# Two heads per turn in the attention loop, and row quantisation moved from a diagonal matmul to ScalarE

### What does this kernel compute?

```python
x = x + layernorm(attn(layernorm(x), Wq, Wk, Wv, Wo))   # 16 heads of 64, window |i-j| <= 128,
                                                        # token 0 sees all and is seen by all
x = x + layernorm(ffn(layernorm(x), w_gate, w_up, w_down))

def act_quant(x):                                  # per token, 8 bits
    s = 127.0 / clip(max(abs(x), -1), 1e-5)
    return clip(round(x * s), -128, 127) / s
def bitlinear(x, w):
    return act_quant(x) @ weight_quant(w).T        # weights to -1, 0, 1 times one scale
def ffn(x):
    return bitlinear(silu(bitlinear(x, w_gate)) * bitlinear(x, w_up), w_down)   # inner width 4096
```

### What was edited?

Phase A: for the blocks with one group per head, heads go two at a time. TensorE's order becomes the scores of heads 2p and 2p+1, then A times V of heads 2p-2 and 2p-1.

Phase B: a tile's whole hidden row block is scaled and rounded ahead of the transposes by two ScalarE activations of 128x2048 into a new buffer `uh` (fp16, value plus 1536). The transposing matmuls read `uh` against a fixed fp16 identity, and ScalarE evacuates each group with one activation (minus 1536) in place of two. The diagonal matrix and its VectorE instruction go. `uh` is one buffer for both tiles of a pair: tile 0's pass is placed behind its maximum, ahead of the deferred tail of the tile before; tile 1's pass behind the eighth group of tile 0.

```diff
         if nt == 4:
             pend = None
-            for hh in range(NH):
-                ghead = self.tick("ghead")
-                aslots = scores_part(hh, ghead, [0])
-                self.caps[("vm", ghead)] = self.t["vMask"]
+            for hp in range(NH // 2):
+                pair = []
+                for hh in (2 * hp, 2 * hp + 1):
+                    ghead = self.tick("ghead")
+                    aslots = scores_part(hh, ghead, [0])
+                    self.caps[("vm", ghead)] = self.t["vMask"]
+                    pair.append((hh, ghead, aslots))
                 if pend is not None:
-                    av_part(*pend)
-                pend = (hh, ghead, aslots)
-            av_part(*pend)
+                    av_part(*pend[0])
+                    av_part(*pend[1])
+                pend = pair
+            av_part(*pend[0])
+            av_part(*pend[1])
...
             def _head0():
-                hold["k0"] = self.bdown_head_v(sg, 0)
+                kvh = self.bdown_head_v(sg, 0)
+                hold["k0"] = self.bdown_head_s(sg, 0, kvh)
                 self.down_tail()
...
-            self.bdown_body(sg, 0, SGT * sg, hold["k0"])
+            def _head1():
+                hold["k1"] = self.bdown_head_s(sg, 1, kvh1)
+            self.bdown_body(sg, 0, SGT * sg, hold["k0"], headfn=_head1)
...
-            self.bdown_body(sg, 1, SGT * sg + 1, kvh1,
+            self.bdown_body(sg, 1, SGT * sg + 1, hold["k1"],
...
-            i_ = v.tensor_scalar(h.diag[t_ % 3][:], h.Ib[:], st[:, 19:20],
-                                 None, ALU.mult)
...
+    def bdown_head_s(self, sg, i, kvh):
...
+        for q in range(2):
+            ksq = self.tick("sUh")
+            if self.R == "s":
+                if q == 0:
+                    self.w("vHmax", kvh)
+                    if ksq > 2:
+                        self.wcap(("uhq", (ksq - 1) // 2))
+                c = slice(2048 * q, 2048 * (q + 1))
+                i_ = self.e.activation(h.uh[:, c], h.Hb[i][:, c],
+                                       AF.Identity, scale=st[:, 19:20],
+                                       bias=h.b1536[:])
+                self.inc(i_, "sUh", 1)
...
-                if icg == 0:
-                    self.w("vHmax", ksu)
+                self.w("sUh", ksu - 1 if icg < 4 else ksu)
...
                     last = self.e.matmul(ps[:, 128 * j:128 * (j + 1)],
-                                         h.Hb[i][:, 128 * icj:128 * (icj + 1)],
-                                         h.diag[t_ % 3][:],
-                                         start=True, stop=True)
+                                         h.uh[:, 128 * icj:128 * (icj + 1)],
+                                         h.I16[:], start=True, stop=True)
...
-                self.e.activation(h.hqTm[:], h.psum[pool][:], AF.Identity,
-                                  bias=h.b1536[:])
-                i_ = self.e.activation(h.hqT[(kvq - 1) % 4][:], h.hqTm[:],
-                                       AF.Identity, bias=h.cm1536[:])
+                i_ = self.e.activation(h.hqT[(kvq - 1) % 4][:],
+                                       h.psum[pool][:], AF.Identity,
+                                       bias=h.cm1536[:])
```

More of the change, by code:

```diff
@@ L1194, in b_gate_up @@
                 if sg > 0 and icb == 0:
-                    self.wcap(("uhq", SGT * (sg - 1) + i + 1))
+                    self.w("sUh", SGT * (sg - 1) + i + 1)
                 st = h.statsC[i]
@@ L1243, in bdown_head_v @@
                             None, ALU.mult)
[L1244 to L1248, removed]
-            i_ = v.tensor_scalar(h.diag[t_ % 3][:], h.Ib[:], st[:, 19:20],
-                                 None, ALU.mult)
+            i_ = v.tensor_tensor(st[:, 21+o:22+o], st[:, 20+o:21+o],
+                                 h.dqb[2][:], ALU.mult)
             self.inc(i_, "vHmax", 1)
         return kvh
+    def bdown_head_s(self, sg, i, kvh):
+        h = self.h
+        st = h.statsC[i]
+        last = None
+        for q in range(2):
[10 more added lines that the diff above has]
+                self.inc(i_, "sUh", 1)
+            last = ksq
+        return last
     def bdown_body(self, sg, i, t_, ksu, headfn=None, defer=False):
@@ L1289, in bdown_body @@
                 self.emit_down(trrec[icg - 3], icg - 3, kfD, pooldown)
-        self.cap(("uhq", t_ + 1))
+        self.cap(("uhq", ksu // 2))
         if headfn is not None:
@@ L1540, in build_and_emit @@
     h.uact = [sbB(f"uact{i}", [128, 1024], FP16) for i in range(2)]
-    h.diag = [sbB(f"diag{i}", [128, 128], BF16) for i in range(3)]
-    h.hqTm = sbB("hqTm", [128, 512], FP16)
+    h.uh = sbB("uh", [128, INNER], FP16)
     h.hqT = [sbB(f"hqT{i}", [128, 512], BF16) for i in range(4)]
```

### What did one profiled run look like?

How to read it: one execution, slowest core, us unless ns; L and a number is a source line. 1 busy time by engine, 2 the same in 40 slices (tenths; PEclk the granted TensorE clock), 3 DMA queues, 4 the chain that set the end, 5 groups by cost and what they waited for, 6 DMA issues and landing times. The chain is left out here.

```text
span 7940.0 us, 120388 instructions; the slowest of 8 cores (7843.0 to 7940.0 us)
## 1 busy us (share of the span) xinstructions
PE 5493.9 (69%) x34145; PEld 2975.1 (37%) x34578; DVE 3740.1 (47%) x8623; ACT 2670.6 (34%) x4224; POOL 93.4 (1%) x184
## 2 busy tenths in 40 slices
PE   3655676665666666556537787788788778878787
PEld 2433343443433444333323333333333333333333
DVE  4555545555554454555434444444444444443433
ACT  0123332334232251332414334433433433333323
POOL 1000000000000000000000000000000000000000
PEclk9766667665667657666558998899899889977787
DMA  3111211112111111111262222232222223222221
GB/s 102 33 49 47 43 30 39 34 39 56 45 39 42 33 40 26 45 43 49 82 200 80 93 87 86 84 99 85 76 93 87 84 85 97 81 75 84 68 84 57
DMA packets 450189, 536.26 MB, mean 68 GB/s; under 512 B 112672, under 2 KB 374816, under 8 KB 448544
## 3 DMA queue, kind: packets, MB, share of 16 engines
q1 hardware_dynamic: 407552, 427.86, 17.6%
q0 software_dynamic: 18432, 33.56, 2.8%
q10 hardware_dynamic: 23584, 67.12, 2.3%
HBM read 486.54 MB, written 75.50 MB: 71 GB/s over the span
## 5 line engine op out<-in xcount | busy, mean ns | idle before, releaser
L1380 PE MATMUL PA<-wd_sb,hqT 128*128 128x512 bf16 x3969 | 1051.3, 415 | 12.7 <-issue 7.4
L71 ACT ACTIVATE Asb<-PC,cm 128x512 bf16<-128x512 f32 x608 | 418.1, 688 | 1154.9 <-PE PC L665 1142.9
L1380 PEld LDWEIGHTS PA<-wd_sb,hqT 128*128 128x128 bf16 x4096 | 419.6, 106 | 485.3 <-issue 172.2
L704 PE MATMUL PE<-Vt,Asb 128*128 128x65 bf16 x1920 | 181.0, 235 | 540.0 <-DVE Asb L71 535.3
L1273 PE MATMUL PC<-diag,Hb 128*128 128x128 bf16 x1024 | 118.1, 249 | 626.9 <-ACT hqT L71 626.4
L1161 PE MATMUL PE<-wgsl,xqT 128*128 128x512 bf16 x1984 | 495.1, 391 | 48.9 <-DMA wd_sb<-wdTd 33.1
L1169 PE MATMUL PB<-wu_sb,xqT 128*128 128x512 bf16 x2046 | 501.1, 389 | 0.1
L1161 PE MATMUL PB<-wgsl,xqT 128*128 128x512 bf16 x1984 | 497.5, 389 | 3.8
L71 ACT ACTIVATE Asb<-PD,cm 128x512 bf16<-128x512 f32 x608 | 418.0, 687 | 243.3 <-PE PD L665 213.9
L1169 PE MATMUL PF<-wu_sb,xqT 128*128 128x512 bf16 x2016 | 495.6, 390 | 1.9
L71 DVE TENSOR_TENSOR Asb<-Asb,M_MID 128x512 bf16<-128x512 bf16 x832 | 353.9, 425 | 281.1 <-ACT Asb L71 239.2
(11 more groups left out here) (188 smaller groups left out, 8117.1 us busy)
## 6 DMA issues: line engine op xcount, KB each, us to landing
wgsl<-wgTd SPq DMA_DIRECT2D x256, 1024.0 KB, 5.3
wld<-wg SPq DMA_DIRECT2D x64, 512.0 KB, 4.1
wld<-wu SPq DMA_DIRECT2D x64, 512.0 KB, 4.2
wld<-wd SPq DMA_DIRECT2D x64, 512.0 KB, 4.4
y<-out_sb ACTq DMA_DIRECT2D x64, 512.0 KB, 2.7
xt<-x POOLq DMA_DIRECT2D x64, 256.0 KB, 5.1
xr<-x POOLq DMA_DIRECT2D x64, 256.0 KB, 4.2
x1d<-x1sl ACTq DMA_DIRECT2D x64, 256.0 KB, 2.0
```

Source lines behind the costliest of these rows:

```text
L71: instr = real(*a, **k)
L704: last = self.e.matmul(h.psum[pool][:, 0:65], h.Asb[:, acol:acol + 128], h.Vt[:, 1040 * kb + 65 * hh:1040 * kb + 65 * (hh + 1)], start=(ki ...
L1380: last = self.e.matmul(h.psum[pooldown][:, 512 * half:512 * (half + 1)], h.hqT[sl2][:, 128 * j:128 * (j + 1)], h.wd_sb[:, 1024 * icj + 512 ...
```

### How long did it take before?

| | |
|---|---|
| time, median of 2 runs | 8106.03 us |
| profiled execution, own time | 7941.65 us |
| its span, slowest core (the 8 cores: 7843.0 to 7940.0) | 7940.0 us |
| PE busy | 5493.9 us (69%) |
| DVE busy | 3740.1 us (47%) |
| ACT busy | 2670.6 us (34%) |
| PE busy in a stretch of 500 us of phase A, 2500 to 3000 | 318.92 us, granted clock 0.63 |
| PE busy in a stretch of 500 us of phase B, 5100 to 5600 | 392.90 us, granted clock 0.89 |

### What was predicted before the run?

The prediction took the order of the heads to bound phase A, and TensorE's wait for ScalarE to cost time in phase B. It summed 8106 - 154 - 45 = 7907 us, said 7915 us, range 7790 to 8030 us.

### Faster or slower?

Faster: a run takes 3.0% less time than it did.

The changed kernel takes 7840.23 us (median of 11 runs) against 8076.6 us (median of 10) for the kernel before, and the ratio of the two is 0.9704, 95% interval 0.9645 to 0.9764. On 7847 us, the lowest time of the kernel before, that is 232 us. Some executions of either kernel have one die at a lower granted clock and take some per cent longer; the medians hold such runs, and the ratios leave them out. The profile of the changed kernel shown here is that of its run of 7619.86 us.

A forecast was written before the change was run, and what follows sets the result against it.

The forecast's parts named there:

- The main cause: Phase A: the order of the heads, not an engine, bounds the loop at 2.81 us for two heads, 1.4 us each.
- That VectorE becomes the limit: Phase A: with pairs, four heads share the loop's latency and VectorE limits, at 1.20 us from mask to mask.
- The term for phase A, 154 us: Phase A: 1.24 us a head, 0.16 us saved, for 60 blocks of 16 heads, 154 us in all.
- The term for phase B, 45 us: Phase B: single evacuations save about 1.5 us a tile; about 1.4 us is left for each of 32 pairs, 45 us.
- The step that failed: Phase B, first tile: the full-row pass takes about 3.6 us, delays the deferred tail about 1.7 us, eats that tile's gain.
- The strongest way to end slower: Heads stay at 1.4 us, first tile's pass costs 5.8 us against 1.6 won: 8240 us; chance 0.04 for over 2% slower.

### Why was the prediction right in its cause and off in both sizes?

**The main cause.** The kernel became faster because A times V now comes two heads behind its scores. Before, TensorE's next scores stood behind an A times V that waited for a mask made just one head earlier, so scores, exp, mask and A times V formed a loop of 2.81 us for two heads, with VectorE idle up to half a microsecond in it. With the pairs alone, and phase B left as it was, the kernel takes 0.9727 of its time (0.9699 to 0.9756), 214 of the 232 us. VectorE's time from a block's first mask to its last scaling, summed over the 60 blocks, falls by 204 us. With single heads and A times V two heads late it takes 0.975: the lag does it, not two heads' scores standing together.

**That VectorE becomes the limit: right.** In the block read from the changed kernel VectorE waits once, 0.46 us at the start, and from then on a head takes its 1.19 us. A second reciprocal, 0.27 us a head with its gap, made the kernel 254 us slower where 960 times 0.27 us are 259.

**The term for phase A, 154 us: mis-sized, measured 226 us.** The prediction read 1.20 us a head off a turn in the trace in which VectorE did not wait, then allowed 1.24, a saving of 0.16 us for each of 960 heads. The row was right: 1.40 less 1.19 is 0.21 us, 202 us for 960 heads, and the 204 us measured inside the blocks agree. The remaining 22 of phase A's 226 us lie ahead of the first block and between the blocks, where the 8 cores of the kernel before differ among themselves by up to 38 us; they are not traced to a line.

**The term for phase B, 45 us: mis-sized, measured about 9 us.** The step that failed is that the full-row pass of the first tile would take 3.6 us, delay the deferred tail (the last steps of the tile before) by 1.7 us and so only eat that tile's gain. It takes 4.28 us and starts only when the row maximum is ready, so that the tail starts 2.7 us later. The first tile, taken as neutral, lost 1.1 us in the pair read, and the second won 1.6 us where about 1.4 were forecast. Of the 21 us by which TensorE was idle less in phase B, 12 went into longer matmuls, a term that the sum did not have. With phase B's change alone the kernel takes 1.0005 of its time (0.9957 to 1.0052). With the first tile's pass on VectorE in place of ScalarE, TensorE's wait at that point falls from 10.56 to 7.83 us and the changed kernel becomes another 99 us faster. So the pass on ScalarE, ahead of the tail, took most of what the single evacuation had won. The Trainium skill bears on this twice. Its page "PSUM — Partial Sum Buffer", section "Engine vs sequencer instructions", says that ScalarE's queue is strictly first in, first out, and the trace agrees: the tail's activation had its input from TensorE and still started directly behind the pass (5114.84 plus 4.28 us, start at 5119.22). Its page "ScalarE: Activation LUTs", section "What ACT_TABLE_LOAD costs", gives about 1990 ns for 2048 columns with a pointer for the bias and 93 ns for another pointer, 2083 ns by estimate; the trace has 2095 ns for a half.

**The sum.** The two errors have opposite signs, 72 us too little in phase A and some 36 us too much in phase B: 199 us were forecast, 232 us measured. That they partly cancel is luck. The median of 7840.23 us lies in the predicted range of 7790 to 8030 us. The strongest way to end slower, heads still at 1.4 us and a pass at full cost, did not come about in phase A; in phase B the loss in the first tile was real, but smaller than the gain in the second (1.1 against 1.6 us).

### What carries over to other kernels?

Where one engine's order interleaves two stages of a pipeline, add up the latency from a stage's start to its use and divide by the items that the order puts between: if that is over the busiest engine's time per item, one more item of lag (here a second head, with the four slots that were there already) buys the difference, up to that engine's own limit. Read that limit off a turn in which the engine did not wait, and use the row as it stands. Work that is moved to an engine off the critical path has to be placed against what that engine does next: behind the first tile's last evacuation the same pass delayed nothing (the next tail still waited 1.90 us for TensorE), and ahead of the tail it delayed that by 2.7 us a pair. No run kept the first tile's pass on ScalarE behind the tail.

### What was not expected of the hardware?

VectorE did the pass far faster than ScalarE: 0.753 us for 128x2048, bf16 to fp16 with scale and addition in one instruction, against 2.095 us. The Trainium skill's page "VectorE: DVE Perf Modes", section "The perf-mode tier table (the rule you actually need)", has 693 ns for a `tensor_scalar` on bf16 in SBUF at 2048 elements; the trace is 60 ns above it, with fp16 out and a pointer for the scale. A VectorE instruction that waits for the one before it starts about 0.10 us after that one's end (mask of 0.42 us at 2611.01, reciprocal at 2611.54), and in a head made of three short instructions, 0.87 us of work, these gaps are the rest of the 1.19 us.
